# A selective-scan block and a four-layer MLP on eight cores: the last scan stage, the step between the two blocks, and the final norm rearranged

## The diff under test

- In the last four steps of stage 7 GpSimd makes the products of steps 12 and 14 too; VectorE makes that of step 15, one state (128x512) at a time, and TensorE begins its transposes on each state. Before, VectorE made 12 and 14 and GpSimd 15.
- The last out-projection is in two parts: the products with channel chunks 0 to 2 are put at positions 13.5 and 14.75 of the last stage, that with chunk 3 comes after the last gate. The transposes of the last chunk go to another bank.
- The RMS norm and the layer norm behind it become one: the layer norm's statistics are taken of the residual times the norm weight, and one root gives the whole factor; the input is added in the same instruction that scales, the mean is taken off later (it does not change the next layer norm), and the sum `x1` is made after the gated layer. GpSimd takes two roots here instead of three.
- The transposes of the normalised tokens, the last layer, its norm and the store go by 128 tokens; before, VectorE took all 512 tokens through each step of that norm and stored halves.
- The flag that chooses the MLP branch is read earlier on TensorE, ScalarE and VectorE.
- Between steps TensorE adds zeros to an open sum bank (`add_zeros`): 7 of them in each full stage, 49 in the last. For that, the sum of a chunk is opened right after the one before it has been closed.
- `keep_warm` of the end: 5, 5 and 112 transposes, against 110.
- Many positions in the tables for all stages move by 0.25 to 1, some by up to 4; the diff shows only the rows new with the change.

```diff
+    "output_last": {"back0": 6, "back1": 9.5, "back2": 13, "part1": 13.5, "part0": 14.75},
...
+    "output_last": {"silu_z": 2, "y0": 5.25, "y1": 8.5, "y2": 12.5},
...
+    "output_last": {"gate0": 5.5, "gate1": 9.75, "gate2": 14},
...
+WARM_AT = {
+    "full": {3.75: 3, 14: 4},
+    "last": {0.5: 2, 1: 8, 5.5: 4, 6.25: 8, 8: 6, 9.5: 4, 11: 2, 11.25: 4, 11.75: 8, 15.5: 3}}
+ROOT_BEHIND = {"full": 2, "states": 2, "last": 1}
+WARM_END = 112
+def product_by_pool(u, k):
+    return not by_pool(k) or (u == STAGES - 1 and k >= STEPS - NG)
 
...
         def await_product(engine, u, k):
 
+            if u == STAGES - 1 and k >= STEPS - NG:
+                engine.wait_ge(hc_end_pool, k - (STEPS - NG) + 1)
+                return
             made = hc_vector if by_pool(k) else hc_pool
             engine.wait_ge(made, PAIRS * outputs(u) + k // 2 + 1)
 
+        def await_last_product(engine, n):
+            engine.wait_ge(hc_end_vector, n + 1)
         def await_saved(engine, u, k):
...
+            begun = []
+            def add_zeros(times):
+                if begun:
+                    for _ in range(times):
+                        pe.matmul(ysum[begun[-1]][0:EC * (TAPS - 1), 0:P], zeros[:].rearrange("p a b -> p (a b)"), ident[:],
+                                  is_transpose=True, start=False, stop=False, skip_group_check=True)
...
                 if u == STATE_ONLY:
                     return
                 c, g = chunk_group(k)
-                if g == 0:
+                if k == 0:
                     start_sums(u, c)
-                await_product(pe, u, k)
+                end = step(u, k) == STEPS * STAGES - 1
+                if not end:
+                    await_product(pe, u, k)
                 for n in range(GROUP):
+                    if end:
+                        await_last_product(pe, n)
                     for t in range(NT):
                         i = pe.matmul(ysum[c % 2][:, t * P:(t + 1) * P], buffer(u, k)[:, n, t * P:(t + 1) * P], ident[:],
                                       is_transpose=True, start=False, stop=(g == NG - 1 and n == GROUP - 1),
                                       skip_group_check=True)
                 i.then_inc(ysum_done, 1)
+                if g == NG - 1:
+                    begun.pop()
+                    if c + 1 < EC:
...
+            def last_out_projection(half, chunks):
+                u, first, last = STAGES - 1, chunks[0] == 0, chunks[-1] == EC - 1
+                if first:
+                    pe.wait_ge(wout_loaded, 16 * (u // HALVES + 1))
+                    to = take_bank("out", u, half)
+                else:
+                    to = work_bank("out", u, half)
+                pe.wait_ge(ygT_made, EC * outputs(u) + chunks[-1] + 1)
+                for t in range(2):
+                    for c in chunks:
+                        tok = (2 * half + t) * P
+                        i = pe.matmul(to[:, t * DIM:(t + 1) * DIM], ygT[:, c, tok:tok + P], wout[:, c, :],
+                                      start=(first and t == 0 and c == 0), stop=(last and t == 1), skip_group_check=True)
+                if last:
                     i.then_inc(out_full, 1)
...
+                for i in range(2):
+                    for w in finished(TENSOR_AT, f"part{i}", u, at):
+                        last_out_projection(i, range(EC - 1))
...
+                add_zeros(WARM_AT["full" if has_next(u) else "last"].get(at, 0))
...
                 stage(u)
+            exact_for['pe'] = read_exact(pe)
             sum_states(STAGES - 1, STEPS - 1)
+            keep_warm(5)
             back_transposes(STAGES - 1, EC - 1)
-            for i in range(2):
-                out_projection(STAGES - 1, i)
-            keep_warm(110)
+            keep_warm(5)
+            for half in range(2):
+                last_out_projection(half, range(EC - 1, EC))
+            keep_warm(WARM_END)
 
...
 
+            def multiply_last(n):
+                buf = buffer(STAGES - 1, STEPS - 1)
+                dve.wait_ge(scan_done, GROUP * (STEPS * STAGES - 1) + n + 1)
+                dve.wait_ge(c_loaded[NG - 1], 16 * outputs(STAGES))
+                dve.tensor_tensor(buf[:, n, :], buf[:, n, :], c_all[NG - 1][:, n, :], ALU.mult).then_inc(hc_end_vector, 1)
             def gate_output(u, c):
...
+            for n in range(GROUP):
+                multiply_last(n)
+            exact_for['dve'] = read_exact(dve)
             gate_output(STAGES - 1, EC - 1)
-            for i in range(2):
-                add_residual(STAGES - 1, i)
 
...
+                pool.tensor_tensor(buffer(u, k)[:], buffer(u, k)[:], c_all[g][:], ALU.mult).then_inc(made, 1)
 
             def root_mean_square(v):
                 pool.wait_ge(sq_made, NT * (v + 1))
@@ -1319,6 +1412,8 @@
                         multiply(n // STEPS, n % STEPS)
                     elif not by_pool(k):
                         inject(step(u, k) + AHEAD)
+                        if product_by_pool(u, k - 1):
+                            multiply(u, k - 1)
                     if has_next(u) and k == ROOT_BEHIND[preparation(u + 1)]:
...
-            for half in range(2):
-                sp.wait_ge(o_made, half + 1)
-                sp.dma_start(tokens_view(out[bass.ds(half * TOK // 2, TOK // 2), :]),
-                             o_sb[:, 2 * half:2 * half + 2, :]).then_inc(out_stored, 16)
-            sp.wait_ge(out_stored, 32)
+            for t in range(NT):
+                sp.wait_ge(o_made, t + 1)
+                sp.dma_start(out[bass.ds(t * P, P), :], o_sb[:, t, :]).then_inc(out_stored, 16)
+            sp.wait_ge(out_stored, 16 * NT)
...
             def transposes():
-                pe.wait_ge(f_y_made, NT)
-                for c in range(DC):
-                    for t in range(NT):
+                for t in range(NT):
+                    pe.wait_ge(f_y_made, t + 1)
+                    for c in range(DC):
                         i = pe.transpose(pt[c][:, t * P:(t + 1) * P], y[:, t, c * P:(c + 1) * P], ident[:])
-                    i.then_inc(yT_full, 1)
+                        if t == NT - 1:
+                            i.then_inc(yT_full, 1)
...
             def last_layer(split):
                 pe.wait_ge(w3_loaded, 16)
-                for half in range(2):
-                    for t in range(2):
-                        tok = (2 * half + t) * P
-                        for k in range(HC):
-                            if half == 0 and t == 0:
-                                await_chunk(2, k, split)
-                            for part in parts(split):
-                                i = pe.matmul(po[half][:, t * DIM:(t + 1) * DIM],
-                                              hidden(2, split)[:, part, k, tok:tok + P],
-                                              w3_sb[split][:, k, :], start=(k == 0 and part == 0),
-                                              stop=(k == HC - 1 and part == parts(split)[-1]))
+                for t in range(NT):
+                    for k in range(HC):
+                        if t == 0:
+                            await_chunk(2, k, split)
+                        for part in parts(split):
+                            i = pe.matmul(po[t], hidden(2, split)[:, part, k, t * P:(t + 1) * P],
+                                          w3_sb[split][:, k, :], start=(k == 0 and part == 0),
+                                          stop=(k == HC - 1 and part == parts(split)[-1]))
                     i.then_inc(o_full, 1)
 
...
+            def scale_residual(half):
+                dve.wait_ge(r_made, 2 * (outputs(STAGES) - 1) + half + 1)
+                part = slice(2 * half, 2 * half + 2)
+                dve.tensor_tensor(y[:, part, :], res[:, part, :],
+                                  nf_sb[:].rearrange("p (a d) -> p a d", a=1).to_broadcast([P, 2, DIM]),
+                                  ALU.mult).then_inc(f_z_made, 1)
+                dve.wait_ge(f_z_made, half + 1)
+                for t in (2 * half, 2 * half + 1):
+                    dve.bn_stats(stats[:, t, :], y[:, t, :]).then_inc(f_stats_made, 1)
+            def add_input():
+                dve.wait_ge(f_sq_made, NT)
+                dve.tensor_scalar(msq[:], sq[:], EPS, EPS * EPS, ALU.mult, ALU.add).then_inc(f_msq_made, 1)
+                for t in range(NT):
+                    dve.wait_ge(f_stats_made, t + 1)
+                    dve.bn_aggr(mom[:, t, :], stats[:, t, :]).then_inc(f_mom_made, 1)
+                dve.wait_ge(f_msq_made, 1)
+                dve.wait_ge(f_mom_made, NT)
+                dve.tensor_tensor(var[:], mom[:, :, 1], msq[:], ALU.add).then_inc(f_var_made, 1)
+                dve.wait_ge(f_rstd_made, 1)
+                dve.tensor_tensor(shift[:], mom[:, :, 0], rs[:], ALU.mult).then_inc(f_shift_made, 1)
+                dve.wait_ge(x_in_loaded, 16)
+                for t in range(NT):
```

(150 more changed lines are left out.)

61 lines of the change are left out of this document (14 added, 47 removed), and 70 rows, old and new, of tables (SCALAR_AT, TENSOR_AT, VECTOR_AT).

## The computation

```python
def rmsnorm(x, w):
    return x * lax.rsqrt(jnp.mean(jnp.square(x), axis=-1, keepdims=True) + EPS) * w

def mamba_mixer(x, ipw, cw, cb, xpw, dtw, dtb, A_log, Dp, opw):      # E = 512 channels, 16 states
    xi, z = jnp.split(jnp.einsum('bld,ed->ble', x, ipw), 2, axis=-1)
    u = silu(causal_conv4(xi, cw) + cb)
    dt_in, Bm, C = jnp.split(jnp.einsum('ble,re->blr', u, xpw), [DT_RANK, DT_RANK + D_STATE], axis=-1)
    dt = jax.nn.softplus(jnp.einsum('blr,er->ble', dt_in, dtw) + dtb)
    A = -jnp.exp(A_log)
    def step(h, inp):
        dt_t, B_t, C_t, u_t = inp
        h = jnp.exp(dt_t[..., None] * A) * h + (dt_t * u_t)[..., None] * B_t[:, None, :]
        return (h, jnp.einsum('ben,bn->be', h, C_t))
    y = scan(step) + u * Dp
    return jnp.einsum('ble,de->bld', y * jax.nn.silu(z), opw)

# x: (4, 1024, 256)
h, residual = _layernorm(x), None
for i in range(4):
    residual = h if residual is None else h + residual
    h = mamba_mixer(rmsnorm(residual, norm_w[i]), ...)
x = x + _layernorm(rmsnorm(h + residual, norm_f_w))
# MLP 256 -> 1024 -> 1024 -> 1024 -> 256, ternary weights with a scale for each output
y = _layernorm(x)
h = silu(y @ w1 * s1) * (y @ w2 * s2)
h = gelu(h @ h1 * t1)
h = gelu(h @ h2 * t2)
return x + _layernorm(h @ w3 * s3)
```

## Where the time went without the edit

| what | value |
|---|---|
| time, median of 3 runs (lowest to highest) | 1189.41 us (1181.9 to 1195.39) |
| the profiled execution: its time, and the span of its slowest core (core 1) | 1199.45 us, 1197.6 us |
| spans of the 8 cores | 1174.6 to 1197.6 us |
| granted TensorE clock, mean of a core | 0.851 to 0.907 |
| PE busy | 1016.3 us (85%) |
| DVE busy | 940.1 us (79%) |
| ACT busy | 684.9 us (57%) |
| POOL busy | 573.9 us (48%) |

### Profiler output for the unedited kernel

The page is one execution under the profiler, slowest core; times in us unless marked ns, Lnnn a source line. Parts: engine busy times, 40 slices in busy tenths (PEclk is TensorE's granted clock), DMA queues, the critical chain, the costliest instruction groups (busy, mean ns, idle before and its releaser), DMA issues. The chain is left out here.

```text
span 1197.6 us, 15054 instructions; the slowest of 8 cores (1174.6 to 1197.6 us)
## 1 busy us (share of the span) xinstructions
PE 1016.3 (85%) x5600; PEld 804.7 (67%) x5600; DVE 940.1 (79%) x955; ACT 684.9 (57%) x1092; POOL 573.9 (48%) x183
## 2 busy tenths in 40 slices
PE   9979998987899879988898789986887787679996
PEld 5566678656776668656765677666753476678885
DVE  4799598979899699969997999969653899936212
ACT  5655655575566656575457547573799754413321
POOL 2175366744673566536675377454731367620000
PEclk9778778989899799988998889876877789887887
DMA  5700334005500552023401571032751730751000
GB/s 164 213 1 1 39 143 146 1 3 127 155 2 3 76 183 84 1 27 124 134 1 21 106 182 37 1 51 77 226 168 28 168 115 1 220 166 29 1 1 19
DMA packets 54570, 97.01 MB, mean 81 GB/s; under 512 B 34080, under 2 KB 40480, under 8 KB 46944
## 3 DMA queue, kind: packets, MB, share of 16 engines
q1 hardware_dynamic: 50832, 84.49, 27.7%
q0 software_dynamic: 3664, 11.53, 3.3%
HBM read 92.87 MB, written 3.26 MB: 80 GB/s over the span
## 5 line engine op out<-in xcount | busy, mean ns | idle before, releaser
L1282 POOL TENSOR_TENSOR hx<-dtu,b_all 128x2048 f32<-128x2048 f32 x63 | 287.3, 4562 | 388.8 <-DVE hx L1190 153.0
L663 PE MATMUL bank<-diag_b,dtuT 128*128 128x128 f32 x2048 | 297.2, 309 | 76.1 <-DVE hx L1158 63.6
L663 PEld LDWEIGHTS bank<-diag_b,dtuT 128*128 128x128 f32 x2048 | 281.7, 220 | 114.0 <-issue 101.8
L643 PE MATMUL bank<-ident,hx 128*128 128x128 f32 x1792 | 247.8, 300 | 52.5 <-DVE hx L1190 37.1
L942 ACT ACTIVATE bank<-dt,aneg 128x512 f32<-128x512 f32 x224 | 152.4, 688 | 217.8 <-DVE hx L1162 216.9
L1295 POOL TENSOR_TENSOR hx<-hx,c_all 128x2048 f32<-128x2048 f32 x56 | 254.6, 4547 | 45.0 <-DVE hx L1162 42.5
L643 PEld LDWEIGHTS bank<-ident,hx 128*128 128x128 f32 x1792 | 229.7, 156 | 67.1 <-DVE hx L1190 40.1
L1158 DVE TENSOR_TENSOR_SCAN hx<-bank,hlast,hx 128x512 f32<-128x512 f32 x128 | 153.6, 1259 | 27.9 <-ACT bank L942 27.9
L1162 DVE TENSOR_TENSOR_SCAN hx<-hx,hlast,bank 128x512 f32<-128x512 f32 x128 | 153.2, 1258 | 0.0
L1190 DVE TENSOR_TENSOR hx<-hx,c_all 128x2048 f32<-128x2048 f32 x56 | 140.7, 2513 | 2.9
L942 ACT ACTIVATE hx<-dt,aneg 128x512 f32<-128x512 f32 x224 | 142.6, 708 | 0.0
(11 more groups left out here) (135 smaller groups left out, 1177.1 us busy)
## 6 DMA issues: line engine op xcount, KB each, us to landing
c_all<-bc_rows SPq DMA_DIRECT2D x28, 1024.0 KB, 7.6
b_all<-bc_rows SPq DMA_DIRECT2D x16, 1024.0 KB, 12.4
diag_b<-diag_rows SPq DMA_DIRECT2D x14, 1024.0 KB, 7.6
c_all<-h_dram SPq DMA_DIRECT2D x8, 1024.0 KB, 6.5
h_True<-h_dram POOLq DMA_DIRECT2D x2, 4096.0 KB, 21.3
win<-w_in_dram SPq DMA_DIRECT2D x4, 1024.0 KB, 6.5
c_all<-w_dram SPq DMA_DIRECT2D x3, 1024.0 KB, 10.1
w_True<-w_dram POOLq DMA_DIRECT2D x3, 1024.0 KB, 13.6
```

The costliest lines, as they stand in the source:

```text
L643: i = pe.matmul(ysum[c % 2][:, t * P:(t + 1) * P], buffer(u, k)[:, n, t * P:(t + 1) * P], ident[:], is_transpose=True, start=False, stop=( ...
L663: i = pe.matmul(slot[n][:, t * P:(t + 1) * P], dtuT[:, t, c * P:(c + 1) * P], diag_b[:, (PE_GROUPS.index(g) * GROUP + n) * NT + t, :], sta ...
L1282: pool.tensor_tensor(buffer(u, k)[:], dtu[u % 2][:, c:c + 1, :].to_broadcast([P, GROUP, TOK]), b_all[POOL_GROUPS.index(g)][:], ALU.mult).t ...
```

## Expected

VectorE was taken to limit the last scan steps, with the seven scan stages and the TensorE-full MLP about unchanged. Gains of 4.5 + 5.8 + 2 + 3 + 0.5 + 2 = 17.8 us made 1171.6 us; predicted 1172 us, range 1160 to 1184.

## On the chip

Run time went down by 2.7%.

The changed kernel took 1159.24 us (median of 4 runs) beside 1190.28 us for the kernel before on the same chip; the ratio is 0.9727, with a 95% interval of 0.9672 to 0.9782. So it is 2.2% to 3.3% faster, where 1.5% was forecast. In some executions of any of these kernels the cores of one die, or of both, have a lower granted clock and the time is some per cent longer (here one of the four, 1199.38 us); ratios are of the other runs alone, and so are the medians of times in the experiments. The profiled execution took 1156.01 us; its slowest core is core 5, with a span of 1154.1 us.

A forecast was written before the change was run, and what follows sets the result against it.

The forecast's parts named there:

- the last steps and the out-projection: Last scan steps and last out-projection: net 4 to 5 us gained in the steps, 5.8 us behind the last gate.
- between the blocks: Norms between out-projection and MLP: 112 warm-up transposes queued on TensorE limit the gain to 1.5 to 2 us of 5.
- the seven stages ahead of the last: Scan stages that keep VectorE almost full: claimed to stay about as they are.
- zeros and moved positions: All stages: zeros cost TensorE little where it waits and may hold the clock; 2 us of gain allowed.
- TensorE take 5 us back: Last scan steps: three quarters of the out-projection, 5.8 us, now lie on TensorE beside injections, taking back 5 us.
- the other terms of this stretch: Last steps: VectorE's two dropped products 4.6 us, four small products with transposes between some 5 us; out-projection behind last gate 5.8 us.
- the earlier read of the flag: Flag choosing the MLP branch, read earlier: perhaps 0.5 us gained.
- The end: Last product to store: 5.8 us becomes about 2.7 us with one tile left, 3 us gained.

## Review

### Why the prediction was wrong, although the direction was right

The forecast was 1172 us with a range of 1160 to 1184 us; the time was 1159.24 us. 31 us were gained where 17.8 were summed up. By the medians of the eight cores it was 32.0 us: 10.3 us more than forecast up to the end of stage 6, 1.6 us more in the last steps and the out-projection, 1.5 us more between the blocks and 0.8 us more in the MLP.

- **Main cause: the moved positions.** The forecast took the seven stages ahead of the last as nearly unchanged, because they keep VectorE almost full, and allowed 2 us for zeros and moved positions together. This is the step that failed. The stages up to the end of stage 6 became 12.3 us shorter (950.5 to 938.2 us, medians of the eight cores), 10.2 us of it in stages 1 to 5 (653.4 to 643.2 us). With all moved positions but the last stage's put into the kernel before, and nothing else of the change, stages 1 to 5 took 641.2 us; with only two of the moves 645.7 us, and the time fell to 0.9927 of before (0.9883 to 0.9970). With the old positions put back into the changed kernel they took 653.7 us again, and without the zeros 643.8 us. Nor is it the granted clock: the kernel with the old positions back had the highest (0.917 to 0.920 as the mean of a core, beside 0.880 to 0.917 in the changed kernel).
- **What is not as sure.** At the end of stage 6 the kernels differ less: with the old positions back it ended at 939.4 us, 1.2 us behind the profiled execution of the changed kernel, as its stage 6 took 106.7 us instead of 111.4 and it began stage 1 5.5 us earlier. So something else that is new, in stage 6, gives about 5 us as well, and the gains do not add up.
- **What the positions do.** In the preparation of stage 6, VectorE's convolution ran beside GpSimd's injection, and one instruction of 0.74 us took 5.00 us. Moving a TensorE convolution ahead of the transposes that release the injection takes the two apart; the stretch fell from 20.5 to 16.2 us in the kernel before and to 16.6 us in the changed one. In step 10 of the full stages VectorE idled 9.11 us for a decay; with one softplus piece put into that wait, 6.39 us are left, and in the kernel before the stretch around it became about 1.5 us shorter in each of four stages. Both stood in the trace of before. There VectorE was busy for 90% of stages 1 to 5 on core 1 (589 of 657 us), so it was not full, and its busy time included what its instructions spent held up.
- **The mechanism of the long instruction.** The Trainium skill, page "SBUF — State Buffer", section "🔬 SBUF: two separate sides", says that VectorE and GpSimd share a pair of ports as "an exclusive lock, not a bandwidth split", for the whole instruction, also where VectorE's instruction has two inputs in SBUF and GpSimd's reads SBUF. The trace agrees: the 5.00 us are close to the 4.45 us that GpSimd's instruction still ran and the 0.74 us of its own. Before, a product of VectorE that began within 0.02 us of one of GpSimd took 6.69 us, about GpSimd's 4.52 us and its own 2.29 us. The 48 products of that core without such a neighbour took 2.27 to 2.29 us. The scans, which take one of their two inputs from PSUM, took 1.19 to 1.29 us each in all 448 cases on that core, 351 of them beside a long instruction of GpSimd. The timeline of before, core 1, has both cases:

```profile
1020.72 6.69 DVE L1190 TENSOR_TENSOR hx<-hx,c_all 128x2048 f32<-128x2048 f32 x1
1020.73 4.52 POOL L1295 TENSOR_TENSOR hx<-hx,c_all 128x2048 f32<-128x2048 f32 x1
...
1027.91 4.53 POOL L1282 TENSOR_TENSOR hx<-dtu,b_all 128x2048 f32<-128x2048 f32 x1 [2.65 <-PE bank L643]
...
1027.94 4.78 DVE L1162 TENSOR_TENSOR_SCAN hx<-hx,hlast,bank 128x512 f32<-128x512 f32 x4
```

- **What the change left.** The same held-up convolution stands once in each of stages 1 to 4 too, in all cores of the kernel before and of the changed one (5.00 to 5.02 us); the moved positions took it away in stage 5 alone. The timelines of stage 1, before (core 1) and after (core 5):

```profile
232.87 8.33 DVE L1096 SCALAR_TENSOR_TENSOR uu<-xi,vec,uu 128x512 f32<-128x512 f32 x6
235.94 4.71 POOL L1282 TENSOR_TENSOR hx<-dtu,b_all 128x2048 f32<-128x2048 f32 x1 [5.39 <-PE bank L643]
```

```profile
234.64 8.33 DVE L1188 SCALAR_TENSOR_TENSOR uu<-xi,vec,uu 128x512 f32<-128x512 f32 x6
237.71 4.71 POOL L1374 TENSOR_TENSOR hx<-dtu,b_all 128x2048 f32<-128x2048 f32 x1 [5.38 <-PE bank L707]
```

- **The last steps and the out-projection: right in kind, 1.6 us too small.** Forecast were 10.3 us, measured 11.9 us. The forecast let TensorE take 5 us back for the part of the out-projection that now lies between the steps. With the out-projection of the changed kernel kept whole behind the last gate, the stretch from the last scan to its end took 13.4 us instead of 10.1, so the division is worth 3.3 us and TensorE takes back 5.8 - 3.3 = 2.5 us. So this term was over-sized by 2.5 us; the other terms of this stretch together gave 0.9 us less than forecast, and no run takes them apart.
- **The norms between the blocks: the right limit, 1.5 us too small.** The forecast said that the 112 transposes of the identity, not the norms, would end last, and gave 2 us, with 0.5 us for the earlier read of the flag. They do end last: with 88 of them the stretch fell from 12.1 to 10.5 us. But they were priced at 133 ns (14.62 us for 110), from a core whose granted clock was 0.81; at 1.00 they take 111 ns (12.39 us for 112), and the stretch became 4.0 us shorter. The read of the flag was not tested apart.
- **The end: right.** Going by 128 tokens behind the last product was forecast at 3 us and measured at 3.0 us.
- **The zeros: nothing to see.** Without the zeros that TensorE adds between steps the time was 0.9616 of before (0.9513 to 0.9719), no worse than with them, and the granted clock in the MLP was the same 1.00. In the MLP the forecast had no gain; it took 84.1 us instead of 84.9, and its granted clock as a mean of the whole MLP was 1.00 instead of 0.97 to 0.98 (six of the eight cores of before; the other two are the next item).
- **The clock of single cores.** In the profiled execution of before, cores 0 and 1 took 96.6 and 96.7 us for the MLP, core 1 at a granted clock of 0.81, and the others 84.5 to 85.5 us, core 5 at 1.00. The lower value is neither of the two levels of 1.2 and 2.4 GHz, and TensorE was busy throughout. The windows view of 60 us of the MLP, core 1 and core 5 of before (us, busy of PE, PEld, DVE, ACT, POOL, granted clock, DMA share, GB/s):

```profile
1100.00:1160.00 60.00, 60.00 (x230) 49.83 (x230) 15.62 (x23) 20.89 (x34) 0.00 (x0) 0.81 0.00 1
...
1100.00:1160.00 60.00, 60.00 (x266) 49.67 (x266) 14.40 (x22) 22.69 (x37) 0.00 (x0) 1.00 0.00 1
```

  That makes 12 us on the slowest core of that execution. It does not explain the change: the medians of the cores differ by 32 us without it, and the changed kernel with its out-projection kept whole had two such cores as well (96.3 us). The profiled execution of the changed kernel had none, so the spans of the slowest cores, 1197.6 and 1154.1 us, differ by more than the times do.

What stays open: why stage 6 takes 107 to 116 us in these kernels, in the kernel before with positions moved longer than without (114.3 and 116.1 us beside 112.0), what makes it shorter in the changed kernel with the old positions back, and which of the other moves give the rest of the gain in stages 1 to 5. Between executions of the same code the beginning of stage 6 moves by 7 us in the median of the cores (827.4 and 820.0 us), so the split between the stages is not known better than to a few us.

### What to carry to other kernels

In a kernel whose engines each follow a fixed order, a "small" move of a position is a change of its own: look in the trace for the instruction it moves, for the wait it could fill, and for what it would release. Compare the longest with the shortest instruction of one group, in every stage; one that takes its own time plus what another engine's instruction still runs points to a lock, and here an order in which the other engine started later removed it. Filler work in an in-order queue should end before the data that it waits for, and is best sized at the full clock.

### What was not expected of the hardware

- A VectorE instruction of 0.74 us took 5.00 us beside a GpSimd one of 4.82 us, and a product of 2.29 us took 6.69 us, while scans with one operand in PSUM took 1.19 to 1.29 us each in either case.
- In one and the same execution two cores took 96.6 and 96.7 us for the MLP and six 84.5 to 85.5 us under the same load; over 60 us of it the granted clock was 0.81 in both of the two, and 1.00 in core 5 of the six.
- GpSimd's root took 1.00 to 1.06 us for 128x4 values and 0.55 to 0.65 us for 128x1, so by tile it is not cheaper in all, but only 0.64 us of it is left behind the last tile.
